# Output products of a 16-pair attention kernel as split float32r products, with a new order in the pair and in the last pair

**Profiler page.** The page is one execution under the profiler, slowest core; times in us unless marked ns, Lnnn a source line. Parts: engine busy times, 40 slices in busy tenths (PEclk is TensorE's granted clock), DMA queues, the critical chain, the costliest instruction groups (busy, mean ns, idle before and its releaser), DMA issues.

```text
span 541.3 us, 21371 instructions
## 1 busy us (share of the span) xinstructions
PE 520.1 (96%) x9002; PEld 406.7 (75%) x9002; DVE 394.8 (73%) x1237; ACT 294.3 (54%) x848; POOL 183.2 (34%) x240
## 2 busy tenths in 40 slices
PE   6998998999999999999999999999999999999965
PEld 6876786778787778777777878777877777777844
DVE  6597767695958687776869595868777686859574
ACT  3867537374654736372737465463637282746451
POOL 4898014133241515142313324151514142322231
PEclk9997999999999999999999999999999999999999
DMA  8910734080807162452618080716244351700002
GB/s 286 387 52 2 311 137 205 27 329 2 346 10 311 45 242 113 145 211 94 262 27 330 3 352 3 314 42 252 103 183 173 109 246 56 299 4 11 2 2 79
DMA packets 18287, 82.65 MB, mean 153 GB/s; under 512 B 3728, under 2 KB 7056, under 8 KB 9744
## 3 DMA queue, kind: packets, MB, share of 16 engines
q1 hardware_dynamic: 18192, 81.29, 38.3%
HBM read 80.24 MB, written 1.05 MB: 150 GB/s over the span
## 4 chain that ended last, share of the span: by engine, by line
PE 88%; DVE 8%; issue 2%; ACT 1%; DMA 1%; POOL 0%; DVEq 0%; POOLq 0%
PE bank L455 25%; PE bank L473 12%; PE bank L609 11%; PE bank L639 11%; PE bank L494 7%; PE bank L599 6%; PE bank L575 3%; PE bank L629 3%; DVE turned_o L1127 2%; PE bank L464 2%; PE bank L660 2%; PE bank L621 2%; PE bank L666 1%; PE bank L528 1%; PE bank L546 1%
## 5 line engine op out<-in xcount | busy, mean ns | idle before, releaser
L408 POOL TENSOR_TENSOR prob_pad<-prob_pad,rloc 128x384 f32<-128x384 f32 (+1 forms) x128 | 99.8, 801 | 294.4 <-DVE rloc L1116 293.2
L827 ACT ACTIVATE prob_pad<-s_neg,ncol 128x192 f32<-128x192 f32 (+1 forms) x256 | 112.1, 440 | 47.4 <-DVE ncol L1045 46.0
L1045 DVE CUSTOM_DVE_ANT_0 s_neg<-bank,mask_l 128x192 f32<-128x192 f32 (+1 forms) x256 | 74.4, 346 | 19.8 <-PE bank L494 18.1
L987 DVE TENSOR_TENSOR kvb<-bank,pos_T 64x512 f32<-64x512 f32 x120 | 82.4, 687 | 2.8
L455 PE MATMUL bank<-xr_h,pw_h 128*128 128x512 f32 x192 | 79.7, 415 | 0.4 <-POOL pw_l L326 0.4
L1122 DVE TENSOR_TENSOR acc<-acc,bank 128x512 f32<-128x512 f32 x64 | 44.0, 688 | 49.3 <-PE bank L639 49.3
L455 PE MATMUL bank<-xr_l,pw_h 128*128 128x512 f32 x192 | 75.3, 392 | 0.0
L455 PE MATMUL bank<-xr_h,pw_l 128*128 128x512 f32 x192 | 74.8, 390 | 0.0
L473 PEld LDWEIGHTS bank<-conv_w,kvb 128*32 128x32 f32 x4096 | 61.3, 111 | 16.8 <-issue 15.8
L473 PE MATMUL bank<-conv_w,kvb 128*32 128x64 f32 x4096 | 72.0, 222 | 1.7 <-issue 1.6
L843 ACT COPY turned_o<-bank 128x512 f32<-128x512 f32 (+1 forms) x112 | 57.6, 560 | 17.6 <-PE bank L609 12.3
(11 more groups left out here) (159 smaller groups left out, 850.7 us busy)
## 6 DMA issues: line engine op xcount, KB each, us to landing
conv_w<-in_conv_dram SPq DMA_DIRECT2D x64, 1024.0 KB, 9.2
proj_w<-in_proj_dram SPq DMA_DIRECT2D x16, 384.0 KB, 3.3
raw<-in_w_dram SPq DMA_DIRECT2D x2, 1024.0 KB, 7.9
out_w<-in_L_attn_w_out_dram SPq DMA_DIRECT2D x16, 128.0 KB, 2.1
acc<-in_x_dram SPq DMA_DIRECT2D x4, 256.0 KB, 3.5
out_dram<-acc SPq DMA_DIRECT2D x4, 256.0 KB, 2.2
pos_T<-in_pos_dram SPq DMA_DIRECT2D x1, 960.0 KB, 20.0
conv_b<-in_bias_dram SPq DMA_DIRECT2D x16, 16.0 KB, 12.1
```

The source lines that it names most:

```text
L408: pool.tensor_tensor(out=prob[:, b % 4, :, lo:KW], in0=prob[:, b % 4, :, lo:KW], in1=rloc[:, b].unsqueeze(2).broadcast_to([P, 2, KW - lo]) ...
L827: act.activation(prob[:, b % 4, h, lo:KW], s_neg[:, b % 2, h, lo:KW], ACT.Exp, bias=ncol[:, b, h:h + 1], scale=-1.0, accum_out=lsum[:, b, ...
L987: dve.tensor_tensor(out=kvb[r, :, c:c + NB // 2], in0=ps[r, :].rearrange("p (n t) -> p t n", t=CBS), in1=pos, op=ALU.add).then_inc(bd2_rea ...
L1045: ins = dve.tensor_tensor_reduce(out=s_neg[:, b % 2, h, lo:KW], in0=p_sim[h][:, (b % 2) * 256 + lo:(b % 2) * 256 + KW], in1=mask_l[:, 1 if ...
```

**Old kernel.**

| what | value |
|---|---|
| time, median of 3 runs | 546.61 us (545.1 to 546.67) |
| profiled execution, its own time | 543.04 us |
| span of its profile | 541.3 us |
| busy PE / PEld / DVE / ACT / POOL | 520.1 / 406.7 / 394.8 / 294.3 / 183.2 us |
| PE share of the chain that ended last | 88% |
| L639, output products: 256 instructions | 62.1 us busy, mean 385 ns |
| L455, projections: 576 instructions | 229.8 us busy |
| L473, convolution: 4096 instructions | 72.0 us busy |

**Reference program.**

```python
def attention(xn, ...):                       # S=1024, DIM=256, H=32, DH=64, W=128, CBS=64
    x = rms_norm(xn, rms_w)
    q, k, v = split(x @ w_qkv)
    kb = (k + tile(k_pos)).reshape(b, H, nc, CBS, DH)
    vb = (v + tile(v_pos)).reshape(b, H, nc, CBS, DH)
    ck = einsum('bhnti,hoit->bhno', kb, kc_w) + kc_b      # the "convolution", 64 positions t
    cv = einsum('bhnti,hoit->bhno', vb, vc_w) + vc_b
    csim = einsum('bhid,bhjd->bhij', q, ck) * SCALE       # masked
    comp = softmax(csim) @ cv
    out = (cw[..., 0:1] + cw[..., 1:2]) * local_attention(q, k, v) + cw[..., 2:3] * comp
    return out.transpose(0, 2, 1, 3).reshape(b, n, H * DH) @ w_out     # the output product
x = x + attention(layernorm(x), ...) + ffn(layernorm(x), ...)
```

**Change tried.** The output product of each 128 tokens, one float32 product before, becomes three float32r products that add up in one bank: high part of the attention output by high and by low part of the weights, and low part by high part. ScalarE writes the high part (`o_high`), VectorE subtracts it from the bank for the low part (`o_low`), and GpSimd splits the output weights (`ow_h`, `ow_l`). One more of the copies of transposed probabilities goes from ScalarE to VectorE (`turned_back(3)`). The convolution groups of a pair hold 16, 8, 16 and 24 positions, and the transposes of the compressed part move ahead. `split_high` stands behind `scale(5)`. The last pair has an order of its own: two groups of its scores and its first transposes run in the pair before, and its second half is built in another bank (`p_conv`).

```diff
-        turned_o = sb("turned_o", [P, 2, 2, 4 * P])
-        prob_T = turned_o[:, 0].rearrange("p s (c b h n) -> p s c b h n", c=2, b=2, h=2)
-        o_T = turned_o[:, 1]
+        turned_pt = sb("turned_pt", [P, 2, 4 * P])
+        prob_T = turned_pt[:].rearrange("p s (c b h n) -> p s c b h n", c=2, b=2, h=2)
+        o_h = sb("o_h", [P, 2, 4 * P], F32R)
+        o_l = sb("o_l", [P, 2, 4 * P], F32R)
+        ow_h = sb("ow_h", [P, DIM], F32R)
+        ow_l = sb("ow_l", [P, DIM], F32R)
...
 
                 scale(0)
                 scale(1)
+                pool.wait_ge(outw_in[s], (i + 1) * 16)
+                pool.wait_ge(filled[1], pr.p * (RING_PER_PAIR // 2) + RING0 // 2)
+                pool.tensor_copy(out=ow_h[:], in_=out_w[s][:]).then_inc(ow_split, 1)
+                pool.wait_ge(ow_split, pr.p * 2 + 1)
+                pool.tensor_tensor(out=ow_l[:], in0=out_w[s][:], in1=ow_h[:], op=ALU.subtract).then_inc(ow_split, 1)
                 scale(2)
                 scale(3)
-                if split:
-                    pool.wait_ge(filled[1], pr.ordinal("q1"))
-                    pool.wait_ge(pc_ready, pr.p + 1)
-                    split_high(s, i + 1, 0)
-                    split_high(s, i + 1, 1)
                 scale(4)
                 scale(5)
                 if split:
+                    pool.wait_ge(filled[1], pr.ordinal("q1"))
+                    split_high(s, i + 1, 0)
+                    split_high(s, i + 1, 1)
                     split_low(s, pr.p + 2, 0)
                     split_low(s, pr.p + 2, 1)
                 scale(6)
...
                 def pv(step):
-                    if step % 2 == 0:
+                    to = o_bank[step // 2]
+                    if step == 2 and not prep:
+                        pe.wait_ge(csim_read, p + 1)
+                    elif step % 2 == 0:
                         pe.wait_ge(o_evac, p * 2 + (step // 2 + FREE_BANK))
                     pe.wait_ge(pt_evac, p * T + (2 * step + 2 + FREE_BANK))
                     for b in (2 * step, 2 * step + 1):
                         for c in range(0 if b else 1, 2):
                             for h in range(2):
-                                last = pe.matmul(p_o[64 * h:64 * h + 64, (b % 4) * P:(b % 4 + 1) * P].rearrange("p (s n) -> p s n", s=2),
+                                last = pe.matmul(to[64 * h:64 * h + 64, (b % 4) * P:(b % 4 + 1) * P].rearrange("p (s n) -> p s n", s=2),
                                                  v_tok[s][:, b - 1 + c, 64 * h:64 * h + 64], prob_T[:, :, c, b % 2, h],
                                                  start=(b == 0 or (b == 4 and c == 0)), stop=True, skip_group_check=True)
                         last.then_inc(pv_done, 1)
...
                             c = (2 * (j % 2) + m) * P
-                            last = pe.matmul(ps[:, m * DIM:(m + 1) * DIM], o_T[:, half, c:c + P], out_w[s][:], start=True, stop=True)
+                            for n, (x, w) in enumerate(((o_h, ow_h), (o_h, ow_l), (o_l, ow_h))):
+                                last = pe.matmul(ps[:, m * DIM:(m + 1) * DIM], x[:, half, c:c + P], w[:], start=(n == 0), stop=(n == 2))
                         return last
 
                     pe.wait_ge(o_evac, p * 2 + (half + 1 + FREE_BANK))
-                    pe.wait_ge(outw_in[s], (i + 1) * 16)
+                    pe.wait_ge(ow_split, p * 2 + 2)
                     item(f"y{j}", f)
...
+                if not prep:
+                    pv(0)
+                    sims(p, s, 3)
+                    turn_probs(1)
+                    pe.wait_ge(ckcv, p + 1)
+                    for g in range(4):
+                        last = pe.matmul(cst_ps[32 * g:32 * g + 32], ck_bd[:], q_T[s][:, g * 256:(g + 1) * 256],
+                                         start=True, stop=True, skip_group_check=True)
+                    last.then_inc(csT_done, 1)
+                    pv(1)
+                    pe.wait_ge(csT_evac, p + 1)
+                    for j in range(2):
+                        last = pe.transpose(p_conv[:, 256 + j * P:256 + (j + 1) * P], cs_T[:, j * P:(j + 1) * P], ident[:])
+                    last.then_inc(csim_done, 1)
+                    turn_probs(2)
+                    pv(2)
+                    turn_probs(3)
+                    comp_turn()
+                    pv(3)
+                    comp_out(0)
+                    comp_out(1)
+                    for j in range(4):
+                        y(j)
+                    return
+
+                pe.wait_ge(w_split, p * 4 + 8)
+                item("k0", project(1, 0))
+                item("k1", project(1, 1))
...
                 pv(0)
                 sims(p, s, 3)
-                if prep:
-                    conv(nx, 16, 32)
-                pv(1)
                 comp_turn()
                 turn_probs(2)
-                if prep:
-                    conv(nx, 32, 48)
+                conv(nx, 16, 24)
+                pv(1)
                 comp_out(0)
-                if prep:
-                    sims(p + 1, nx, 0)
+                conv(nx, 24, 40)
+                sims(p + 1, nx, 0)
                 pv(2)
                 turn_probs(3)
                 comp_out(1)
                 y(0)
+                if p == NP - 2:
+                    sims(p + 1, nx, 1)
                 y(1)
                 pv(3)
-                if prep:
-                    conv(nx, 48, CBS).then_inc(conv_done, 1)
+                conv(nx, 40, CBS).then_inc(conv_done, 1)
+                if p == NP - 2:
+                    turn_probs(0, p + 1)
                 y(2)
+                if p == NP - 2:
+                    sims(p + 1, nx, 2)
                 y(3)
...
                     act.wait_ge(pv_done, p * T + (2 * step + FREE_PV))
                     lo = 0 if step else 128
-                    for sub in range(1 if step == 2 else 2):
-                        act.copy(turned_o[:, 0, sub, lo:], p_pt[sub][:, lo:]).then_inc(pt_evac, 1)
+                    for sub in range(1 if step > 1 else 2):
+                        act.copy(turned_pt[:, sub, lo:], p_pt[sub][:, lo:]).then_inc(pt_evac, 1)
+
+                o_bank = [p_o, p_o if prep else p_conv]
+
+                def o_high(half):
+                    act.wait_ge(comp_done, p * 2 + half + 1)
+                    act.wait_ge(pv_done, p * T + (4 * half + 4 + FREE_PV))
+                    act.copy(o_h[:, half], o_bank[half][:]).then_inc(oh_ready, 1)
...
+                if not prep:
+                    turned(1)
+                    exps(p, 6)
+                    act.wait_ge(csT_done, p + 1)
+                    act.copy(cs_T[:], cst_ps).then_inc(csT_evac, 1)
+                    exps(p, 7)
+                    act.wait_ge(cs_ready, p + 1)
+                    act.activation(c_e[:], c_s[:], ACT.Exp).then_inc(ce_ready, 1)
+                    turned(2)
+                    turned(3)
+                    evac("c0")
+                    o_high(0)
+                    o_high(1)
+                    return
...
+                evac("t0")
                 turned(1)
+                evac("c0")
                 exps(p, 6)
                 exps(p, 7)
-                evac("c0")
                 turned(2)
-                if prep:
-                    exps(p + 1, 0)
+                o_high(0)
+                exps(p + 1, 0)
                 turned(3)
-                if prep:
-                    exps(p + 1, 1)
+                exps(p + 1, 1)
+                if p == NP - 2:
+                    exps(p + 1, 2)
+                o_high(1)
+                if p == NP - 2:
+                    exps(p + 1, 3)
+                    turned(0, p + 1)
+                    exps(p + 1, 4)
+                    exps(p + 1, 5)
...
-                def turned_2():
-                    dve.wait_ge(pt_done, p * T + (6 + FREE_PT))
-                    dve.wait_ge(pv_done, p * T + (4 + FREE_PV))
-                    dve.tensor_copy(turned_o[:, 0, 1], p_pt[1][:]).then_inc(pt_evac, 1)
+                def o_low(half):
+                    dve.wait_ge(oh_ready, p * 2 + half + 1)
+                    dve.tensor_tensor(out=o_l[:, half], in0=o_bank[half][:], in1=o_h[:, half], op=ALU.subtract).then_inc(o_evac, 1)
+
+                def turned_back(step):
+                    dve.wait_ge(pt_done, p * T + (2 * step + 2 + FREE_PT))
+                    dve.wait_ge(pv_done, p * T + (2 * step + FREE_PV))
+                    dve.tensor_copy(turned_pt[:, 1], p_pt[1][:]).then_inc(pt_evac, 1)
...
+                    row_scale(4, 2)
+                    scores(p, 6)
+                    scores(p, 7)
+                    y_add(3, Pair(i, 0), PAIR_ITEMS)
+                    dve.wait_ge(csim_done, p + 1)
+                    dve.tensor_tensor(out=c_s[:], in0=csim_ps, in1=mask_c[:].unsqueeze(2).broadcast_to([P, T, 2, NB]), op=ALU.add).then_inc(csim_read, 1)
+                    dve.wait_ge(csim_read, p + 1)
+                    cs2 = c_s[:].rearrange("p b h n -> p (b h) n")
```

(153 more changed lines are left out.)

3 lines of the change are left out of this document (removed).

**Estimate beforehand.** TensorE was taken to bound the pairs, with 88% of the chain of waits. Output products (9.5 us) and the last pair (4 us) summed to 13.5 us, from 546.6 to 533 us, range 529 to 539.

**Effect.** The edit saved 2.4% of the run time.

| | before | after |
|---|---|---|
| median of 4 runs | 545.88 us (545.1 to 546.67) | 532.88 us (531.59 to 533.39) |
| profiled execution, its own time | 543.04 us | 532.86 us |
| span of its profile | 541.3 us | 531.1 us |

The ratio is 0.9758, with a 95% interval of 0.9732 to 0.9784: the kernel became 13.0 us faster. The two profiled executions differ by 10.2 us only, because the profiled one of before was faster than every one in the median of before.

The account below looks back on a forecast made before the run.

Parts of the forecast that it names:

- cheaper output products: Output products on TensorE: 24 float32r instructions take 3.02 us instead of 3.65, saving 0.63 us a pair, 9.5 us in 15 pairs.
- the last pair: Last pair, first matmul to last: 16.9 us instead of 22.9, less 2.1 us added to the pair before; 4 us saved.
- The copies in series: Ahead of the second half's products with v: 1.3 us in series, covered by 8 more positions; at most 1.5 us either way.
- The rival that the prediction named: evac("c1") delays ScalarE's exponentials; products with v wait twice a pair, 2 us in all, ending at 563 us; slower 0.05.

**Why the prediction was right, and where it was not.**

The forecast was 533 us, within 529 to 539, by 9.5 us from cheaper output products and 4 us from the last pair. The time is 532.88 us, 13.0 us under the 545.88 us of before. The total came true; one of its two terms did not, and other amounts took its place.

**The main cause is the output product, and it was forecast well.** A product of 128 by 256 was a float32 one that the trace shows as two instructions, 0.228 us each (16 in 3.65 us a pair). It became three float32r ones of 0.130 us on the mean (24 in 3.13 us). The prediction took 0.126 us each from the feed-forward products of the same shape and forecast 0.63 us a pair; the pair period fell from 29.16 to 28.57 us, 0.59 us, and 14 pairs got 8.64 us shorter. With float32 products put back into the new order they took 3.71 us a pair, the period was 29.16 us again and the kernel took 541.36 us, over 8 us more than the changed one (0.9945 of the kernel before on its chip, where the changed one had 0.9758). The Trainium skill says in FP8 and Floating Point Precision, TensorE Precision Notes, that true FP32 takes four passes through the array. If each float32r product is one such pass, three against four would be an estimate of 0.75; by the trace it was 3.13 to 3.65 us, 0.86, so the measured gain is smaller.

**The copies in series: right that they are covered, and the covering is a condition, not a detail.** The prediction said that the high part on ScalarE and the low part on VectorE, 1.3 us in series, are hidden behind a convolution group and the scores. In the trace they end 0.09 us before the products with v start. The working of that step was off: it counted 8 more positions of the convolution, 0.5 us, as the added cover. The change puts a whole group of 16 positions between the compressed output that the high part waits for and the scores, where none stood before; it starts 1.03 us before the scores. With only 0.5 us there the low part would have ended about 0.4 us late, an estimate from these durations, so the small size of the loss came true with help from a miscount. With the order of before in the middle pairs and everything else of the change kept, TensorE waited for the low part twice a pair, 16.1 us in 14 pairs, the period was 29.73 us, and the kernel took 548.16 us, 0.8% slower than the kernel before on the same chip (interval 0.5% to 1.1%). So split products in the old order lose even with the new last pair, the new order with float32 products has the old period, and the middle pairs win only with both. That kernel with float32 products was still 2.8 us faster than the one before on its chip, 1.8 us of which its profile shows in the last two pairs. The rival that the prediction named, waits in each pair, is what happens without the new order; it named the wrong place for it (ScalarE's late exponentials) and twice its size (2 us a pair against 1.15).

**The last pair: the term that was mis-sized.** 4 us were forecast as saved: 16.9 us from its first matmul to its last in place of 22.9, less 2.1 us added to the pair before. Measured were 20.5 us from the first matmul to the last in the profile of the changed kernel, and 18.1 us in the run with the old order of the middle pairs, whose last pair is the same and met a full clock. In the two profiles the last pair and the one before it together took 55.15 us before and 54.64 us after, which is 0.5 us less; their cheaper products alone give twice that (0.52 us a pair), so the new order of the last pair gave nothing in this profile. Three things took the rest, as far as the runs show:

- The half clock. In the changed kernel's profile the granted clock was 0.50 (1.2 GHz in place of 2.4) for 6.8 us, from 515.8 us on, and 16 products with v took 1.98 us in place of 1.09. The last pair took 23.62 us from its first products on. In the run with the old order of the middle pairs the same last pair met a clock of 1.00 and took 21.2 us: 2.4 us less.
- The split of the output weights on GpSimd, 1.2 us, stands ahead of the scaling that TensorE waits for. Put behind that scaling it made the last pair 0.84 us shorter, at the same mean clock of 0.92 in both, in one execution of each.
- The pair before the last grew by 2.45 us over the usual period, where 2.1 us were forecast.

With the old last pair and split products the kernel took 535.52 us, 3.0 us more by the medians and 4.4 to 4.9 us by the ratios to the kernel before on each chip. So the new last pair pays, but partly because the old one got worse: it took 28.0 us where that of before took 26.0. Of these 2.0 us, 1.1 us had been lost behind a half clock of 3.4 us before any copy in series was due, and the waits for the copies in series grew by 1.2 us.

**What stood in for the missing 4 us.** In the profiled executions, 1.05 us came from the stretch ahead of the first pair: there the clock was at half for 6.8 us in the kernel before, from 43.8 us on, and for 3.4 us in the changed one. The other 2.8 us are the distance between the profiled execution of before (543.04 us) and the median of before (545.88 us); no profile of such a slower execution was taken. On a second and a third chip the kernel before took 542.1 to 548.3 us at mean granted clocks of 0.994 down to 0.984, and its slowest execution had the lowest clock. So it is likely, but only argued, that more half clock lies in those 2.8 us. The sum of 13.5 against 13.0 us is therefore in part a coincidence.

**What to carry to other kernels.**

Price a split product from a product of the same shape in the trace, and then price what makes its parts: here 0.6 us a pair was gained on TensorE and 1.15 us of waits for copies in series had to be hidden to keep it. When a copy becomes two in series, look at what stands between its producer and its consumer on the bound engine, and move work there in the same change. In a tail with gaps, read the granted clock of that stretch before counting saved idle time, since a half clock can take back what a shorter chain gives.

**What the runs showed of the hardware that was not expected.**

In the last pair the granted clock fell to a half in TensorE's longest wait of that pair or up to 1.1 us behind it, and the same wait did not always bring it. In the changed kernel TensorE waits 2.16 us ahead of its third group of products with v. In its first profile the clock fell 1.54 us into that wait and stayed at half for 6.8 us; in its second it fell 1.94 us into it and stayed for 3.4 us; with the weight split moved behind the scaling it fell 0.2 us after it, for 3.4 us. The busy times by stretch of the second profile, up to the fall and behind it:

```profile
515.35:517.29 1.94, 0.00 (x0) 0.00 (x0) 1.79 (x6) 0.81 (x2) 1.10 (x2) 1.00 0.00 0
517.29:520.70 3.41, 3.19 (x40) 2.89 (x42) 1.99 (x7) 0.20 (x2) 0.62 (x1) 0.50 0.03 5
```

With float32 products, and with the old order of the middle pairs, the same wait of 2.2 us left the clock at 1.00; with 15 filler products, which close that wait, it stayed at 1.00 too. The kernel before had waits of 1.4, 0.5 and 1.9 us in its last pair and kept 1.00 to its end, while the run with that last pair and split products had the same three waits and fell 1.1 us behind the last of them, for 3.4 us. Before the first pair TensorE waited 2.67 us in the kernel before, and the clock fell 2.0 us into that wait. At the start the half clock took 6.8 us (in one stretch or in two), 3.4 us or nothing, and the first pair began at 75.3 to 75.5, 74.3 to 74.6 or 72.94 us accordingly. The Trainium skill, TensorE: Matmul & The Clock Gate, in its Part 1, tells of a clock gate with these two levels and says that the window of its activity monitor runs freely, so that the same kernel differs from run to run with its phase; the spread seen here agrees with that.
